# A reordered front, value products in pairs and twelve places for exponentials in a fused four-layer kernel

**Profiler page.** One profiled execution on the slowest core, in us unless ns is written; L12 is line 12 of the kernel. 1 busy time (PEld: TensorE's weight loads), 2 busy tenths in 40 slices (PEclk: granted clock), 3 DMA queues, 4 the chain that ended last, 5 costly groups with the idle time before them and its releaser, 6 DMA issues.

```text
span 849.9 us, 11154 instructions
## 1 busy us (share of the span) xinstructions
PE 771.3 (91%) x3946; PEld 438.2 (52%) x3946; DVE 566.5 (67%) x658; ACT 501.2 (59%) x844; POOL 139.5 (16%) x120
## 2 busy tenths in 40 slices
PE   7979999999999989999999979899999799877985
PEld 4834643333333333333344326687776476665763
DVE  3344447888788767878898232747568756878773
ACT  3522237777777766777777683536556555556461
POOL 3252551011102011000002304720210001001010
PEclk9965558999999987999999997999999999989996
DMA  6477145226273640527104111410000000000001
GB/s 176 100 260 137 68 87 143 69 89 132 84 203 91 138 150 24 123 65 184 23 10 119 24 48 45 124 51 1 1 1 0 2 1 0 25 2 0 25 1 49
DMA packets 41958, 61.09 MB, mean 72 GB/s; under 512 B 23344, under 2 KB 25520, under 8 KB 38384
## 3 DMA queue, kind: packets, MB, share of 16 engines
q1 hardware_dynamic: 41904, 60.39, 26.7%
HBM read 43.20 MB, written 15.34 MB: 69 GB/s over the span
## 4 chain that ended last, share of the span: by engine, by line
PE 69%; DVE 14%; ACT 7%; issue 4%; DMA 4%; SPq 2%; POOL 0%; ACTq 0%; DVEq 0%; POOLq 0%
PE ps L1627 14%; PE ps L1643 12%; PE ps L1588 9%; PE ps L340 8%; PE ps L342 8%; PE ps L341 7%; DVE neg_max L1252 3%; DMA hyp_w<-in_hyp 2%; DVE std L1329 2%; PE ps L1607 2%; ACT probs L1007 1%; DVE amax L1399 1%; PE ps L1511 1%; ACT hyp_sb L1021 1%; DVE ht L1413 1%
## 5 line engine op out<-in xcount | busy, mean ns | idle before, releaser
L1252 DVE TENSOR_REDUCE neg_max<-ps 128x1 f32<-128x1024 f32 x256 | 303.8, 1221 | 104.2 <-PE ps L1588 104.0
L1007 ACT ACTIVATE probs<-ps 128x512 f32<-128x512 f32 x512 | 267.8, 605 | 99.6 <-PE ps L1627 99.6
L1627 PE MATMUL ps<-q_st,k_st 50*128 50x512 f32 x384 | 151.1, 470 | 5.9 <-ACT probs L1007 5.1
L1588 PE MATMUL ps<-k_st,q_st 48*128 48x512 f32 x384 | 141.5, 487 | 8.9 <-ACT hyp_sb L1021 7.1
L1643 PE MATMUL ps<-probs,v_aug 128*17 128x512 f32 x1024 | 140.1, 620 | 0.7 <-ACT probs L1007 0.7
L1627 PEld LDWEIGHTS ps<-q_st,k_st 50*128 50x128 f32 x384 | 68.1, 194 | 118.6 <-ACT probs L1007 97.7
L1588 PEld LDWEIGHTS ps<-k_st,q_st 48*128 48x128 f32 x384 | 64.6, 210 | 33.6 <-DVE neg_max L1252 17.6
L340 PE MATMUL ps<-up_hi,n_hi 128*128 128x512 f32 x128 | 55.7, 435 | 4.1 <-DVE ht L1389 4.1
L340 PE MATMUL ps<-n_hi,ffn_hi 128*128 128x512 f32 x128 | 55.5, 433 | 0.8 <-issue 0.8
L1367 DVE TENSOR_TENSOR gf<-act_sb,ps 128x512 f32<-128x512 f32 x32 | 21.9, 685 | 44.6 <-ACT act_sb L1094 44.4
L341 PE MATMUL ps<-up_hi,n_lo 128*128 128x512 f32 x128 | 51.5, 402 | 0.0
(11 more groups left out here) (191 smaller groups left out, 1194.7 us busy)
## 6 DMA issues: line engine op xcount, KB each, us to landing
hyp_w<-in_hyp SPq DMA_DIRECT2D x16, 1024.0 KB, 6.0
d_qk<-qk_sb SPq DMA_DIRECT2D x24, 256.0 KB, 5.0
q_st<-d_qk SPq DMA_DIRECT2D x30, 128.0 KB, 5.5
k_st<-d_qk SPq DMA_DIRECT2D x30, 128.0 KB, 7.2
unit_raw<-in_ffn SPq DMA_DIRECT2D x8, 384.0 KB, 7.0
x_t<-in_x SPq DMA_DIRECT2D x4, 512.0 KB, 5.0
d_qk<-qk_more SPq DMA_DIRECT2D x8, 256.0 KB, 4.1
d_o<-av_sb SPq DMA_DIRECT2D x64, 32.0 KB
```

Of the source, the lines that this page charges most:

```text
L1007: nc.scalar.activation(probs[:, score_slot(m)], ps[:, ST_BANK + m % 3, :], ACT.Exp, scale=SCALE).then_inc(exp_done, 1)
L1252: nc.vector.tensor_reduce(neg_max[:, u % 2, col:col + 1], ps[:, bank:bank + 2, :].rearrange("p h x -> p (h x)"), axis=AX.X, op=ALU.max, ne ...
L1588: last = nc.tensor.matmul(ps[:, MAX_BANK + 2 * (n % 2) + half, :], q_st[slot][to, at:at + P], k_st[slot][to, (2 * half + p) * CH:(2 * half ...
L1627: nc.tensor.matmul(ps[:, ST_BANK + m % 3, :], k_st[slot][to, key:key + P], q_st[slot][to, at:at + CH], start=True, stop=True).then_inc(st_ ...
```

**Timings so far.**

| what | us |
|---|---|
| median of three runs | 854.47 |
| the profiled execution's own time | 851.67 |
| its span in the profile | 849.9 |
| TensorE matmul busy | 771.3 (91%) |
| VectorE busy | 566.5 (67%) |
| ScalarE busy | 501.2 (59%) |
| TensorE's share of the chain that ended last | 69% |
| share of that chain in loads of the generated weights' groups (hyp_w) | 2% |

**Reference program.**

```python
# layer 0: 16 heads of 16, 1024 tokens, batch 2
h = gamma * rmsnorm(x) + beta
q, k, v = split(h @ W_q.T), split(h @ W_k.T), split(h @ W_v.T)
attn = softmax(scale * einsum('bnqd,bnkd->bnqk', q, k))
x = x + a_alpha * (einsum('bnqk,bnkd->bnqd', attn, v) @ W_o.T)
x = x + f_alpha * (silu(n @ gate_w.T) * (n @ hidden_w.T) @ out_w.T + out_b)
# layer 1: layer norm, a tanh bias of the condition
# layer 2: val * gelu(gate) quantised to 8 bits, times ternary weights:
wq = clip(round(down_w / mean(abs(down_w))), -1, 1) * mean(abs(down_w))
# layer 3: the weights of the adapter are generated:
Wd_b = Wd + ((h_lang @ Wdd.T + bdd) * 0.1).reshape(B, BN, D)   # Wu_b in the same way
```

**Patch.** The exponentials get twelve places instead of eight, the scores run eleven ahead of the value products instead of seven (at their start), and the value products of two steps stand next to each other. In the front, four qk jobs move from ahead of the rows into the prefill, the third and fourth qk job change places, the first rows wait for three of the first four jobs' stores instead of all four and for fewer normalised chunks, and the ternary weights (load, sum, mean, rounding) move from the front to the end of the attention. The prefill has 29 items. A group of generated weights is loaded ahead of a unit's other transfers. Cut to the core:

```diff
-PSLOTS = 8
+PSLOTS = 12
-LEAD = 27
+LEAD = 29
+AHEAD = 3 * JH - 1
...
-        jobs = ([("q", c, m) for c in (0, 1) for m in (0, 2)]
+        jobs = ([("q", 0, 0), ("q", 0, 2), ("q", 1, 2), ("q", 1, 0)]
...
 # SyncE
-                sp.wait_ge(x_loaded[0], 16)
                 load_x(1)
...
-                sp.dma_start(down[:], down_in).then_inc(down_loaded, 16)
+                sp.dma_start(wo_raw[:], wo_in).then_inc(wo_loaded, 16)
...
+                    if u == UNITS - 2:
+                        sp.wait_ge(st_ready, JH * KT * (UNITS - 2))
+                        sp.dma_start(down[:], down_in).then_inc(down_loaded, 16)
+                    for n in range(HGROUPS - 2):
+                        if HYP_HOST[n] == u + 1:
+                            load_group(n + 2)
                     if u + 1 < UNITS:
                         load_neg(u + 1)
...
-                            if n + 2 < HGROUPS:
-                                load_group(n + 2)
                             store_group(n)
...
 # ScalarE
                 high_of_h(0)
+                high_of_qk(0)
                 high_of_h(1)
-                for n in range(2):
-                    high_of_qk(n)
+                high_of_qk(1)
+                high_of_qk(2)
                 act.wait_ge(w1_loaded[1], 16)
                 nc.scalar.copy(w1_hi[:, :, D:], w1_raw[:, :, D:]).then_inc(w_hi_done, 1)
+                high_of_qk(3)
...
-                            after_score[JH * (g + 1) + 3] = item[1]
+                            after_score[JH * (g + 2) + 3] = item[1]
...
 # VectorE
-                dve.wait_ge(down_loaded, 16)
-                nc.vector.tensor_reduce(wmean[:, 0:1], ...)
...
                     if item[0] == "row":
                         maximum(n, item[1], item[2])
+                        if n in (1, 2):
+                            scaled1(n + 1)
...
+                sum_down()
                 for st in steps[:EARLY]:
...
 # TensorE, max_row
-                            pe.wait_ge(first_loaded, 16 * 24)
+                            pe.wait_ge(first_loaded, 16 * 18)
+                        elif u == 1 and row == 0:
+                            pe.wait_ge(second_loaded, 16 * 6)
...
                         if n == 0:
-                            pe.wait_ge(xn1_done, NCH)
-                            pe.wait_ge(tern_step, 1)
+                            pe.wait_ge(xn1_done, 2)
+                            pe.wait_ge(cv_done, 1)
...
 # TensorE, the front and the attention
-                project_qk(4)
                 spread1(3)
-                for n in range(5, 8):
-                    project_qk(n)
-                pe.wait_ge(wsum_done, 1)
-                pe.wait_ge(xn1_done, NCH)
-                nc.tensor.matmul(ps[:, WSUM_BANK, 0:1], mean_w[:], wmean[:, 0:1], ...)
-                prefill(plan[0], [(project_qk, n, part) for n in range(8, 16) for part in range(2)]
+                prefill(plan[0], [(project_qk, n, part) for n in range(4, 16) for part in range(2)]
                         + [(project_v, n, part) for n in range(4, 8) for part in range(2)])
...
-                for m in range(2 * JH - 1):
+                for m in range(AHEAD):
                     score(m)
...
                 for g in range(STEPS):
-                    values(g)
+                    if g % 2 == 0:
+                        values(g)
+                        values(g + 1)
...
-                    beside(plan[g + 1], range(min(JH * (g + 2) - 1, last_score),
-                                              min(JH * (g + 3) - 1, last_score)))
+                    beside(plan[g + 1], range(min(AHEAD + JH * g, last_score),
+                                              min(AHEAD + JH * (g + 1), last_score)))
```

More of the change, by code:

```diff
@@ L285, in build @@
         av_sb = place("av_sb", [P, 2, CH], F32)
-        down = place("down", [P, NJ, D], F32)
         neg_max = place("neg_max", [P, 2, UROWS], F32)
@@ L298, in build @@
         std1 = place("std1", [P, NCH, P], F32)
+        cursor[0] = attn_at
+        down = place("down", [P, NJ, D], F32)
+        assert cursor[0] <= attn_at + 2 * S * 4
         cursor[0] = second_at
@@ L359, in build @@
         wo_loaded, table_loaded = sem("wo_loaded"), sem("table_loaded")
-        qk_ready, qk_hi, qk_lo, qk_copied = sem("qk_ready"), sem("qk_hi"), sem("qk_lo"), sem("qk_copied")
+        qk_ready, qk_hi, qk_copied = sem("qk_ready"), sem("qk_hi"), sem("qk_copied")
+        qk_lo_first, qk_lo_rest = sem("qk_lo_first"), sem("qk_lo_rest")
         v_ready, v_copied = sem("v_ready"), sem("v_copied")
@@ L368, in build @@
         stack_loaded = [sem(f"stack_loaded{n}") for n in range(RING)]
-        first_loaded = sem("first_loaded")
+        first_loaded, second_loaded = sem("first_loaded"), sem("second_loaded")
         neg_loaded = sem("neg_loaded")
@@ L389, in build @@
                                                  sem("gen_step"))
-        STAT_BANK, SPREAD_BANK = (0, 1, 4, 5), (4, 5, 4, 5)
-        PRE_BANK, COND_BANK, WSUM_BANK = 7, 5, 4
+        STAT_BANK, SPREAD_BANK = (0, 1, 2, 3), (4, 5, 2, 3)
+        PRE_BANK, COND_BANK, WSUM_BANK, IDLE_BANK = 7, 4, 6, 2
         ST_BANK, AV_BANK, MAX_BANK = 0, 3, 4
@@ L418, in job_free @@
         def job_free(n):
-            if n in (0, 4, 5):
+            if n in (0, 2, 3):
                 return None
@@ L423, in job_free, with lo_made @@
                 return pre_done, 1
-            if n < 4:
-                return std1_done, n - 1
-            before = jobs[n - 6] if n < 12 else jobs[n - 4]
+            if n < 6:
+                return std1_done, n - 3
+            if n < 10:
+                return v_copied, n - 5
+            if n < 12:
+                return xn1_done, n - 7
+            before = jobs[n - 4]
             if before[0] == "v":
                 return v_copied, v_jobs.index(before) + 1
-            if before[1] < 2:
-                return qk_lo, q_jobs.index(before) + 1
-            return qk_copied, q_jobs.index(before) - 7
+            return qk_copied, q_jobs.index(before) - 3
+        def lo_made(n):
+            return (qk_lo_first, n + 1) if n < 4 else (qk_lo_rest, n - 3)
         items = max_items()
@@ L551, in first_stack @@
                     buf, which = ((q_st, Q_PARTS), (k_st, K_PARTS))[m // 2]
-                    sp.wait_ge((qk_hi, qk_lo)[part], n + 1)
+                    sp.wait_ge(*((qk_hi, n + 1), lo_made(n))[part])
                     for t in range(2):
@@ L565, in store_parts @@
                     row = ((c // 2) * NQ + (m % 2) * 2) * 2 * HD
-                    for part, made in ((0, qk_hi), (1, qk_lo)):
-                        sp.wait_ge(made, n + 1)
+                    for part, made in ((0, (qk_hi, n + 1)), (1, lo_made(n))):
+                        sp.wait_ge(*made)
                         sp.dma_start(d_qk[m // 2, part, row:row + 4 * HD, c % 2],
@@ L747, in _ @@
                 sp.wait_ge(st_ready, 4 * STEPS)
+                sp.wait_ge(tern_step, 5)
                 for u in range(2):
@@ L778, in low_of_qk @@
                 def low_of_qk(n):
-                    pool.wait_ge(qk_copied, n - 7)
+                    pool.wait_ge(qk_copied, n - 3)
                     nc.gpsimd.tensor_tensor(qk_slot(n)[:, 1], qk_full[:, n % 2],
                                             qk_slot(n)[:, 0].bitcast(F32),
-                                            ALU.subtract).then_inc(qk_lo, 1)
+                                            ALU.subtract).then_inc(qk_lo_rest, 1)
                 def set_ones(slot):
@@ L820, in conditioning_scalars, with make_ternary @@
                     nc.gpsimd.tensor_copy(ident16[:], ident32[:]).then_inc(vec_step, 1)
+                def make_ternary():
+                    pool.wait_ge(tern_step, 2)
+                    nc.gpsimd.tensor_scalar(down[:], down[:], wmean[:, 2:3], MAGIC,
+                                            ALU.mult, ALU.add).then_inc(tern_step, 1)
+                    pool.wait_ge(tern_step, 3)
+                    nc.gpsimd.tensor_scalar(down[:], down[:], -MAGIC, 1.0,
+                                            ALU.add, ALU.min).then_inc(tern_step, 1)
+                    pool.wait_ge(tern_step, 4)
+                    nc.gpsimd.tensor_scalar(tern[:], down[:], -1.0, 0.0,
+                                            ALU.max, ALU.add).then_inc(tern_step, 1)
                 def generate_weights():
@@ L872, in _ @@
                 nc.gpsimd.memset(v_aug[:, :, :, HD:HD + 1], 1.0).then_inc(v_ones_set, 1)
-                pool.wait_ge(w_hi_done, 3)
-                nc.gpsimd.tensor_tensor(wo_lo[:], wo_raw[:], wo_hi[:].bitcast(F32),
-                                        ALU.subtract).then_inc(w_lo_done, 1)
                 pool.wait_ge(h_lo_done, KD * NCH - 2)
                 nc.gpsimd.memset(hyp_c[:], 0.0).then_inc(hypc_zeroed, 1)
-                for n in range(8, 16):
+                for n in range(4, 16):
                     low_of_qk(n)
+                    if n == 9:
```

(115 more changed lines are left out.)

20 lines of the change are left out of this document (4 added, 16 removed).

**Estimate beforehand.** It took VectorE to bound the prefill and a ring of engines the attention: 40 us gained in front, 15 to 37 lost in attention, up to 10 returned by earlier loads, together about 15 gained: 840 us, range 818 to 868.

**Outcome.** The kernel now needs 6.7% more time.

| kernel | median us | ratio to before, 95% interval |
|---|---|---|
| before (measured beside the change) | 854.01 (853.25 to 854.56) | |
| after | 909.89 (907.51 to 916.06, 4 runs) | 1.0666 [1.0612, 1.0720] |

A forecast was written before the change was run, and what follows sets the result against it.

The forecast's parts named there:

- the ring: Attention: score, exponential, fourth score and values, rather than TensorE's sum, set a step of 2.65 us.
- pairing lengthens the ring: Attention: a hole of about 1.85 us in scores and rows; 15 to 37 us lost over some 115 steps.
- soon runs at 1.00: Attention: TensorE's clock, at 0.50 at 112 to 116 us, soon reaches full speed.
- strongest way to the other side: Front: the clock falls anyway, only a few us come back, attention's loss remains, about 870 us; 0.32 for slower overall.
- the front gives 40 us if the clock holds: Front: 40 us gained from a shorter prefill, rows starting near 36 us and attention's first steps at full clock.
- VectorE's rows then bound the prefill at about 40 us: Prefill: 29 rows at about 1.2 us plus a few us for two scalings, about 40 us in place of 66.
- earlier loads of the generated weights return up to 10 us: Waits for generated weights, 2% of the chain of waits: earlier loads may return up to 10 us.

The follow-up runs named there:

- value products apart: The changed kernel with only the pairing undone, each step's value products at that step again: 843.38 us; with the second stack's loads also later, 840.28 us.
- small fillers among the pairs: The changed kernel plus four small products of zeros (48 rows, 128 columns) among the scores in three of four pairs of a unit: 1004.68 us.
- half the value products apart: The changed kernel with pairing undone and the value products cut to 256 of 512 columns, half the attention's sums left out: 884.25 us.
- extra products over 128 rows of the array: The changed kernel plus one product of zeros between a pair's two blocks of scores: 875.17 us with 256 columns, 884.30 us with 512.
- 256 columns: The changed kernel plus one product of zeros, 256 columns wide, between a pair's two blocks of scores: 875.17 us, ratio 1.0258.

**Why the prediction was wrong.**

840 us were forecast, 818 to 868, and 909.89 was measured. The main cause of the measured time is the pairing of the value products: undone alone it gives 843.38 us, 66 us less. At least 35 of the 66 come from TensorE's clock, which falls to half (1.2 GHz) between pairs; with an extra product of zeros between the two halves of a pair the clock of the middle of the attention rises from 0.82 to 0.94 and the kernel to 875.17 us, at an unchanged 5.72 us for a pair at full clock. The other 32 (875.17 against 843.38) go with the ring, in which scores, exponentials and rows wait for each other's places, and which has a longer hole in it, at nearly the same clock (0.94 and 0.96).

Point by point:

- That pairing lengthens the ring, as the three score banks and two pairs of row banks stay: right in mechanism and size. 5.55 to 5.95 us were forecast for two steps, and a plain pair at full clock takes 5.72, against 5.30 before. ScalarE idles 1.44 us and VectorE 1.12 us in each pair.
- That attention "soon runs at 1.00" and goes on so: this is the step that failed. The sum priced every pair at full clock, at which the kernel before ran there (0.98 from 200 to 480 us). With the pairs it did not stay: a third of the attention (32%, 7% before) now ran at half clock, and a plain pair that catches it takes 6.2 to 7.9 us instead of 5.72. The prediction knew the clock as a matter of the front alone, and its strongest way to the other side was a fall in the front, 870 us.
- That the front gives 40 us if the clock holds, because VectorE's rows then bound the prefill at about 40 us: half of the gain came, and the bound was wrong too. The wait for the ternary weights' sum went and the first row started at 36.3 us as forecast, but a store queued behind twelve loads stopped TensorE for 4.42 us at 74 us, the clock fell, and the first value product came 21.4 us earlier. With those loads later it came at 89.0 us instead of 100.67 (value products apart in both), but 5.37 us were then lost on the next maxima, and the kernel was no faster within the intervals (840.28 and 843.38 us). There the clock held at 1.00 and the prefill, from the first row to the first score, still took 47.8 us (66.9 in the kernel before) rather than about 40: VectorE was busy for 37.78 us, as forecast, but TensorE for 46.69, so it was TensorE that bounded it.
- That earlier loads of the generated weights return up to 10 us: 8.7 us of TensorE's waits for them went to none. No run isolates what that is worth.
- Not foreseen: the lookahead itself costs about 1 us a unit with the products apart, as the copy of a unit's sums now stands in the ring (3.67 us instead of 2.65 for that step).

The prediction took the fall of the clock for a matter of waiting. The Trainium skill, page "TensorE: Matmul & The Clock Gate", section "HAM oscillation — how this bites in real kernels", lays the return to half rate to idle gaps in which TensorE waits for a DMA. The stall of 4.42 us at 74 us agrees with it: the clock was 0.50 from 79 us on. In the attention it doesn't suffice: from 99.85 to 540 us no wait of TensorE was longer than 0.8 us, and ahead of the fall at 119 us it was busy 0.95 to 1.00 of each microsecond by its records. The next section of that page of the Trainium skill, "A second HAM failure mode: psum-queue depth-cycling", tells of a kernel whose clock swings because of frequent short idles between groups of matmuls. That is closer: 24 of the 34 falls came behind a wait of TensorE of 0.4 us or more, but ten came behind none over 0.2. Nor does TensorE's busy time order the runs. Over 200 to 480 us TensorE was busy for 95% at a clock of 0.77 with small fillers among the pairs (the slowest of that kernel's runs), for 94% at 0.62 with half the value products apart, and for 93% at 0.96 with the whole ones apart.

What stays open is which property of the work holds the clock. With extra products over 128 rows of the array it held (0.94 and 0.99), with four small ones over 48 rows it didn't (the mean clock of the whole run was 0.845 to 0.885, against 0.883 without them). But the small ones also made the pair longer (6.89 us), and the large ones filled waits too: TensorE's waits of over 0.3 us in the attention went from 60 to 25 with 256 columns. So rows, columns, spacing and short waits were not told apart.

**What to carry to other kernels.**

A ring of engines that wait for each other need not be bounded by TensorE's work (an extra product of 0.63 us a pair cost a plain pair nothing here), but that work still counts for TensorE's clock: before work is put in lumps, or taken away, ask what each stretch between the lumps leaves for the array. Price a reordering at both clocks, and look at the granted clock in windows of a microsecond, since a busy share of 92% (257.58 of 280 us, at a clock of 0.82) hides the loss. Grouping two steps' products did not pay here, where TensorE had such slack: the hole that it made in the supply of two other engines cost more than it saved.

**What the runs showed of the hardware.**

- TensorE's clock fell to half 34 times in one attention, most often 2.9 to 4.5 us after the last value product, and in 20 of the 34 it returned while value products ran (119 and 122.4 us in the windows above, with matmuls over 48 and 50 rows before the fall). Between those products and 24 of the falls TensorE's longest wait was of 0.4 to 0.8 us, in one case 2.4; before the other ten it was under 0.2 us.
- Leaving work out made the kernel slower: half the columns of the value products took the clock from 0.96 to 0.62 and the time from 843.38 to 884.25 us. Adding useless work made it faster: 909.89 to 875.17 us.
- In the prefill TensorE was busy for all of 79 to 94 us, at 0.50, and the clock didn't rise; in the attention that followed it rose at about 105 us, 5.5 us after the first pair of value products began. In the kernel before it was busy for all of 52 to 112 us at 0.50.
